# Domain-wise attention in fp32: T and values as 64x64 quarter products, x in batched transfers, the input permuted by transfers

### Which function is being tuned?

```python
keys = jnp.einsum('bfe,eo->bfo', inputs, W_key)
values = jnp.einsum('bfe,eo->bfo', inputs, W_Value)
Wq = W_Query_domains[idx]                      # (B, 64, 64), by domain
querys = jnp.einsum('bfe,beo->bfo', inputs, Wq)
q, k, v = (a.reshape(b, f, H, HD) for a in (querys, keys, values))
scores = jnp.einsum('bihd,bjhd->bhij', q, k) / np.sqrt(HD).astype(np.float32)
attn = jax.nn.softmax(scores, axis=-1)
out = jnp.einsum('bhij,bjhd->bihd', attn, v).reshape(b, f, e)
out = out + jnp.einsum('bfe,eo->bfo', inputs, W_Res)
out = jax.nn.relu(out)
mean = jnp.mean(out, axis=-1, keepdims=True)
var = jnp.mean(jnp.square(out - mean), axis=-1, keepdims=True)
out = (out - mean) * jax.lax.rsqrt(var + EPS) * gamma + beta   # gamma, beta by domain
```

### Which lines change?

- T: instead of two products of a 128x128 block-diagonal weight with 250 columns, four of 64x64 quarters, one for each pair of row half r and column half e. Quarter (r, e) makes head r^e of sample e. The two quarters off the diagonal read a copy of x with the halves exchanged (`xsw`). T lies in two banks (`ps_t2`), a bank for each r; `a_sb` and `a_tab` no longer hold zeros, and `wres`, `wv` and `perm_id` follow the new order of the heads.
- Values: for each pair two products with 64 rows and 50 weight columns, on opposite quarters, instead of one with the block-diagonal x. The second sample's values start at partition 64, and so `vbd` and the turned softmax rows have 114 rows, with zeros between; ScalarE copies each half by its own rows instead of scaling all rows by a mask.
- Softmax rows stand at a pitch of 64 in `e_sb`, 50 of them used.
- `xbd` and `xsw` are loaded in three batches for each pass (2, 2 and 1 chunks), the first one ahead of its pass, instead of two transfers a chunk.
- The permutation of the gathered input is done by two transfers instead of a copy on ScalarE; the gather is issued one place earlier. The input is turned in three lumps, through one bank.
- The order on TensorE within a chunk is now: turned softmax rows, attention times values, scores, T, values, results turned back, residual; the input's lumps stand after scores and at the end. (The diff shows what was moved there at its new place alone.)

```diff
-XT_LUMPS = [(0, 5), (5, 5)]
+XT_LUMPS = [(0, 4), (4, 3), (7, 3)]
 BK_LUMPS = [(0, 3), (3, 3), (6, 4)]
+X_LOADS = [(0, 2), (2, 4), (4, 5)]
+X_LOAD_OF = [0, 0, 1, 1, 2]
 BUF3 = [0, 1, 2, 0, 1]
...
-        ps_t, ps_s, ps_pt, ps_v, ps_y, ps_bk = (
+        ps_s, ps_pt, ps_v, ps_y, ps_bk, ps_xt = (
             ctx.enter_context(nc.psum_tensor(n, [P, 512], F32))
-            for n in ("ps_t", "ps_s", "ps_pt", "ps_v", "ps_y", "ps_bk"))
-        ps_xt = ctx.enter_context(nc.psum_tensor("ps_xt", [P, 2, 512], F32))
-        a_banks = [(ps_xt[:, 0, :], ps_xt[:, 1, :]), (ps_y, ps_bk)]
+            for n in ("ps_s", "ps_pt", "ps_v", "ps_y", "ps_bk", "ps_xt"))
+        ps_t2 = ctx.enter_context(nc.psum_tensor("ps_t2", [P, 2, 512], F32))
+        ps_t = ps_t2[:, 0, :]
+        a_banks = [(ps_t2[:, 1, :], ps_xt), (ps_y, ps_bk)]
...
         xbd = sb("xbd", [P, U, PC, 2, F])
-        a_sb = sb("a_sb", [P, U, H, 2, E])
+        xsw = sb("xsw", [P, U, PC, F])
+        a_sb = sb("a_sb", [P, U, H, E])
         t_sb = sb("t_sb", [P, 3, PC, H, F])
...
+            def load_x(t, g):
+                lo, hi = X_LOADS[g]
+                p0 = chunk(t, lo) % (U * ITS * 2) * PC
+                for s in range(2):
+                    mine, other = slice(s * E, (s + 1) * E), slice((1 - s) * E, (2 - s) * E)
+                    px = bass.ds(p0, (hi - lo) * PC)
+                    sp.dma_start(xbd[mine, lo:hi, :, s, :].rearrange("p u q j -> p (u q) j"), xt[mine, px, :]
+                                 ).then_inc(xb_in[g], 16)
+                    sp.dma_start(xsw[mine, lo:hi, :, :].rearrange("p u q j -> p (u q) j"), xt[other, px, :]
+                                 ).then_inc(xb_in[g], 16)
             def body(t, on):
                 for u in range(U):
                     if "front" in on:
...
                         c = chunk(t, u)
                         ge(sp, S["t_mm"], c - 4)
                         d = sp.value_load(gdom[0:1, bass.ds(c, 1)], min_val=0, max_val=D - 1)
-                        sp.dma_start(a_sb[:, u, :, :, :].rearrange("p h s e -> p (h s e)"),
-                                     a_tab[:, bass.ds(d, 1), :, :, :].rearrange("p a h s e -> p (a h s e)")
+                        sp.dma_start(a_sb[:, u, :, :].rearrange("p h e -> p (h e)"),
+                                     a_tab[:, bass.ds(d, 1), :, :].rearrange("p a h e -> p (a h e)")
                                      ).then_inc(a_in[u], 16)
-                        if u == 0 and "xt_on" in on:
-                            sp.wait_ge(S["xt_ev"], t * 2)
-                        ge(sp, S["s_mm"], c - 4)
-                        ge(sp, S["v_mm"], c - 4)
+                    if "xt" in on and u == 0:
+                        sp.wait_ge(S["x_in"], (t + 1) * 32)
+                        sp.sem_inc(S["sp_go"], 1)
+                        ge(sp, S["xt_mm"], t * 3)
                         for s in range(2):
-                            r = slice(s * E, (s + 1) * E)
-                            sp.dma_start(xbd[r, u, :, s, :], xt[r, pairs(c), :]).then_inc(xbd_in[u], 16)
+                            sp.dma_start(xint[0:NP, :, s, :], xin[0:NP, s, :, :]).then_inc(S["xc_in"], 16)
                     if u == 0 and "bk" in on:
                         j = t - 11
...
                         sp.wait_ge(S["y_ev"], (j // ITS + 1) * (U * ITS))
                         sp.dma_start(yst[:, :, :], yt[:, bass.ds(j % ITS * FI, FI),
                                                       bass.ds(j // ITS % 2 * NP, NP)]).then_inc(S["y_in"], 16)
...
+                    if "front" in on and u == 1:
+                        ge(sp, S["v_mm"], (t - 5) * U - 1)
+                        load_x(t, 1)
+                    if "front" in on and u == 2:
+                        ge(sp, S["v_mm"], (t - 5) * U)
+                        load_x(t, 2)
+                    if "ahead" in on and u == 4:
+                        sp.wait_ge(S["xt_ev"], (t + 1) // ITS * (ITS * 3))
+                        sp.sem_inc(S["sp_go"], 1)
+                        if "front" in on:
+                            sp.wait_ge(S["v_mm"], (t - 5) * U + 2)
+                        load_x(t + 1, 0)
...
+                    if u == 1 and "x" in on:
+                        pool.wait_ge(S["xc_in"], (t + 1) * 32)
+                        x_list(t + 1)
+                    if u == 2 and "x" in on:
+                        gather_x(t + 1)
...
+            def x_out(t, g, on):
+                f0, nf = XT_LUMPS[g]
+                act.wait_ge(S["xt_mm"], t * 3 + g + 1)
+                if "lag" in on and g == 0:
+                    act.wait_ge(S["rt_mm"], (t - 5) * U)
+                    act.wait_ge(S["t_mm"], (t - 5) * U)
+                    for b in range(len(X_LOADS)):
+                        act.wait_ge(xb_in[b], (t - 5) * 64)
+                nc.scalar.activation(
+                    xt[:, bass.ds(t // ITS % 2 * NP, NP), bass.ds(t % ITS * FI + f0, nf)],
+                    ps_xt[:, 0:nf * NP].rearrange("p (f q) -> p q f", f=nf), ACT.Copy).then_inc(S["xt_ev"], 1)
...
-                    if "xt" in on and u == 1:
-                        act.wait_ge(S["x_in"], (t + 1) * 32)
-                        ge(act, S["xt_mm"], t * 2)
-                        nc.scalar.activation(xint[0:NP, :, :, :].rearrange("p f s e -> p s f e"), xin[0:NP, :, :, :],
-                                             ACT.Copy).then_inc(S["xc_done"], 1)
...
+                    if "xt" in on and u == 3:
+                        x_out(t, 0, on)
+                    if "xt" in on and u == 4:
+                        x_out(t, 2, on)
+                    if "front" in on:
+                        c, b = chunk(t, u), BUF3[u]
+                        act.wait_ge(S["t_mm"], c + 1)
+                        ge(act, S["s_mm"], c - AGO3[u] + 1)
+                        nc.scalar.activation(t_sb[:, b, :, :, :],
+                                             ps_t2[:, :, 0:HW_].rearrange("p r (q i) -> p q r i", q=PC),
+                                             ACT.Copy).then_inc(S["t_ev"], 1)
+                    if "xt" in on and u == 3:
+                        x_out(t, 1, on)
                     if lagged(on, u, 1):
                         c, b = chunk(t, u, 1), (u - 1) % U
-                        act.wait_ge(S["sub_done"], c + 1)
-                        nc.scalar.activation(e_sb[0:TOK, b, :], e_sb[0:TOK, b, :], ACT.Exp).then_inc(S["e_exp"], 1)
                         act.wait_ge(S["v_mm"], c + 1)
                         ge(act, S["av_mm"], c - 4)
                         for s in range(2):
+                            r = slice(s * E, s * E + F)
                             last = nc.scalar.activation(
-                                vbd[0:TOK, b, :, :, s, :],
-                                ps_v[0:TOK, 0:PC * E].rearrange("p (q h d) -> p q h d", q=PC, h=H),
-                                ACT.Copy, scale=vmask[0:TOK, s:s + 1])
+                                vbd[r, b, :, :, s, :],
+                                ps_v[r, 0:PC * E].rearrange("p (q h d) -> p q h d", q=PC, h=H), ACT.Copy)
                         last.then_inc(S["v_ev"], 1)
+                        act.wait_ge(S["sub_done"], c + 1)
+                        nc.scalar.activation(e_sb[0:TOK, b, :, 0:F], e_sb[0:TOK, b, :, 0:F], ACT.Exp
+                                             ).then_inc(S["e_exp"], 1)
...
+            def x_turn(t, g):
+                f0, nf = XT_LUMPS[g]
+                ge(pe, S["xt_ev"], t * 3 + g)
+                for f in range(nf):
+                    last = nc.tensor.transpose(ps_xt[:, f * NP:(f + 1) * NP],
+                                               xint[0:NP, f0 + f, :, :].rearrange("p s e -> p (s e)"),
+                                               ident[0:NP, 0:NP])
+                last.then_inc(S["xt_mm"], 1)
...
             def body(t, on):
                 j = t - 11
                 for u in range(U):
-                    if "front" in on:
-                        c = chunk(t, u)
-                        if u == 0 and "xt_on" in on:
-                            pe.wait_ge(S["xt_ev"], t * 2)
-                        pe.wait_ge(a_in[u], (t - 4) * 16)
-                        ge(pe, S["t_ev"], c)
-                        for h in range(H):
-                            last = nc.tensor.matmul(ps_t[:, h * HW_:(h + 1) * HW_],
-                                                    a_sb[:, u, h, :, :].rearrange("p s e -> p (s e)"),
-                                                    xt[:, pairs(c), :].rearrange("p q f -> p (q f)"),
-                                                    start=True, stop=True)
-                        last.then_inc(S["t_mm"], 1)
+                    if lagged(on, u, 3):
+                        c, b = chunk(t, u, 3), (u - 3) % U
+                        pe.wait_ge(S["e_norm"], c + 1)
+                        ge(pe, S["pt_ev"], c)
+                        e = e_sb[0:TOK, b, :, :].rearrange("p g j -> p (g j)")
```

(145 more changed lines are left out.)

14 lines of the change are left out of this document (5 added, 9 removed).

### What does the profiler show before the change?

One profiled execution on the slowest core, in us unless ns is written; L12 is line 12 of the kernel. 1 busy time (PEld: TensorE's weight loads), 2 busy tenths in 40 slices (PEclk: granted clock), 3 DMA queues, 4 the chain that ended last, 5 costly groups with the idle time before them and its releaser, 6 DMA issues.

```text
span 8421.7 us, 288439 instructions
## 1 busy us (share of the span) xinstructions
PE 8107.8 (96%) x91083; PEld 7204.0 (86%) x91083; DVE 6155.1 (73%) x10882; ACT 6153.4 (73%) x12245; POOL 6049.8 (72%) x6948
## 2 busy tenths in 40 slices
PE   6999999999999999999999999999999999999995
PEld 4888888888888888888888888888888888888884
DVE  5677777777777777777777777777777777777775
ACT  2777777777777777777777777777777777777773
POOL 1577777777777777777777777777777777777776
PEclk8999999999999999999999999999999999999997
DMA  1444444444444445444444444444444444444442
GB/s 46 109 132 134 132 133 132 134 132 135 131 135 130 134 132 135 131 134 132 133 133 132 133 132 132 132 133 132 134 131 134 132 134 132 133 132 134 132 126 78
DMA packets 1899855, 1080.88 MB, mean 128 GB/s; under 512 B 1600560, under 2 KB 1811896, under 8 KB 1899827
## 3 DMA queue, kind: packets, MB, share of 16 engines
q1 hardware_dynamic: 1783667, 639.34, 29.8%
q0 software_dynamic: 116160, 441.18, 18.0%
HBM read 238.21 MB, written 216.28 MB: 54 GB/s over the span
## 4 chain that ended last, share of the span: by engine, by line
PE 68%; DMA 12%; SPq 11%; issue 4%; ACT 3%; DVE 1%; POOL 1%; ACTq 0%; POOLq 0%; DVEq 0%
PE ps_t L731 15%; PE ps_s L773 12%; PE ps_y L742 11%; DMA a_sb<-a_tab 11%; PE ps_v L790 10%; PE ps_y L797 6%; PE ps_xt L754 5%; PE ps_pt L783 5%; SPq L275 5%; PE ps_bk L764 3%; SPq L282 3%; ACT xt L651 3%; SPq L264 2%; PE ps_y L695 0%; ACTq L651 0%
## 5 line engine op out<-in xcount | busy, mean ns | idle before, releaser
L356 POOL TENSOR_TENSOR e_sb<-e_sb,sm 100x500 f32<-100x500 f32 x1650 | 1850.2, 1121 | 1251.7 <-DVE sm L552 1243.4
L564 DVE TENSOR_REDUCE mx<-ps_s 100x10 f32<-100x500 f32 x1650 | 1115.2, 676 | 1538.4 <-PE ps_s L773 1426.0
L731 PE MATMUL ps_t<-xt,a_sb 128*128 (+1 forms) x6600 | 1695.2, 379 | 139.0 <-DMA a_sb<-a_tab 138.1
L773 PE MATMUL ps_s<-xbd,t_sb 128*100 128x100 f32 x16500 | 1777.9, 255 | 0.0
L790 PE MATMUL ps_v<-wv,xbd 128*100 128x64 f32 x16500 | 1678.8, 249 | 0.0
L773 PEld LDWEIGHTS ps_s<-xbd,t_sb 128*100 128x100 f32 x16500 | 1604.7, 168 | 37.6
L671 ACT ACTIVATE e_sb<-e_sb 100x500 f32<-100x500 f32 x1650 | 1022.6, 620 | 818.4 <-DVE e_sb L569 774.2
L790 PEld LDWEIGHTS ps_v<-wv,xbd 128*100 128x100 f32 x16500 | 1587.0, 168 | 0.0
L658 ACT ACTIVATE pt_sb<-ps_pt 100x500 f32<-100x500 f32 x1650 | 968.5, 587 | 818.7 <-PE ps_pt L783 735.1
L731 PEld LDWEIGHTS ps_t<-xt,a_sb 128*128 128x128 f32 x6600 | 1228.7, 190 | 387.6 <-issue 256.0
L742 PEld LDWEIGHTS ps_y<-pt_sb,vbd 100*64 100x64 f32 x33000 | 1095.5, 137 | 531.0 <-issue 529.8
(11 more groups left out here) (105 smaller groups left out, 9317.9 us busy)
## 6 DMA issues: line engine op xcount, KB each, us to landing
a_sb<-a_tab SPq DMA_DIRECT2D x1650, 128.0 KB, 2.1
xbd<-xt SPq DMA_DIRECT2D x3300, 62.5 KB, 2.2
yst<-yt SPq DMA_DIRECT2D x330, 625.0 KB, 4.0
xin<-in_x,x_idx POOLq DMA_INDIRECT x660, 3.9
out_y<-o_sb,o_idx POOLq DMA_INDIRECT x660
gb_sb<-gb_scratch,g_idx POOLq DMA_INDIRECT x330, 3.8
xt<-in_w_q SPq DMA_DIRECT2D x1, 128.0 KB, 3.0
g_tab<-gdom_scratch SPq DMA_DIRECT2D x5, 6.4 KB
```

Of the source, the lines that this page charges most:

```text
L356: nc.gpsimd.tensor_tensor(v, v, r, ALU.mult).then_inc(S["e_norm"], 1)
L564: nc.vector.tensor_reduce(out=mx[0:TOK, b, :], in_=sv, axis=AX_X, op=ALU.max).then_inc(S["max_done"], 1)
L731: last = nc.tensor.matmul(ps_t[:, h * HW_:(h + 1) * HW_], a_sb[:, u, h, :, :].rearrange("p s e -> p (s e)"), xt[:, pairs(c), :].rearrange( ...
L773: last = nc.tensor.matmul(ps_s[0:TOK, q * TOK:(q + 1) * TOK], t_sb[:, BUF3[b], q, :, :].rearrange("p h i -> p (h i)"), xbd[:, b, q, :, :]. ...
```

### What were the times without the change?

| | before |
|---|---|
| time, median of 3 runs | 8415.51 us (8414.46 to 8424.28) |
| time of the profiled execution | 8423.83 us, span 8421.7 us |
| TensorE busy (PE) / weight load (PEld) | 8107.8 us (96%) / 7204.0 us (86%) |
| VectorE / ScalarE / GpSimd busy | 6155.1 / 6153.4 / 6049.8 us (73 / 73 / 72%) |
| share of the DMA engines' time, queue q1 (SyncE) / q0 (GpSimd) | 29.8% / 18.0% |
| chain that ended last | PE 68%, DMA 12%, SyncE's queue 11%, issue 4%, ACT 3% |
| mean granted clock of TensorE, as a share of full speed | 0.989 |

### Did it help?

New time over old: 1.180, so slower.

The changed kernel takes 9933.04 us (median, 9929.79 to 9943.29), the one before 8419.90 us beside it: ratio 1.180, 95% interval 1.178 to 1.182. It is slower by 1513 us.

A forecast was written before the change was run, and what follows sets the result against it. The prediction took TensorE to bound the kernel (busy 8107.8 of 8421.7 us). Shorter T and values save 970 us, earlier loads most of a 133 us wait, giving about 7310; 40 back makes 7350, range 6950 to 8050.

The forecast's parts named there:

- a copy that lay off the path: ScalarE's permuting copy of the gathered input: ScalarE loses it, and the prediction gave it no time in the sum.
- the earlier loads: Loads of x issued earlier: said to take most of T's 133 us wait for a transfer.
- The quarter products: T in quarters without zeros, values in halves side by side: T from 0.84 to 0.5 us, values 0.85 to 0.6.
- two at a time: Case for T on TensorE: only two quarters run at once, which keeps T at 0.84 us a chunk.
- The strongest other side: Strict order on TensorE: only neighbours overlap, T grows to 1.04 us, values stay 0.85, about 8610 us; slower 0.13.
- The price of changing between products: Switching between tilings on TensorE, together with the other engines beginning to hold it up: 40 us back.
- 0.59 us a chunk: Saving on TensorE from T at 0.5 and values at 0.6 us: 970 us in all.
- 4.2 us a chunk: TensorE's expected time a chunk after the change; other engines, at 3.7, then begin to hold it up.

### Why was the prediction wrong?

The forecast was 7350 us, faster; measured were 9933 us, slower by 1513 us.

**The main cause** is that the permutation moved from ScalarE to two transfers of 125 rows a pass, and that 125 rows are spread over few DMA engines. They moved at 90 GB/s, against 245 with 126 rows and 288 with 128; at about 18 GB/s for one engine these are the rates of five, 14 and 16 engines, each the largest divisor of the row count up to 16. In each pass SyncE was held for 3.9 us in issuing them and for 3.2 us more in issuing the result transfer behind them (0.63 us before), so that the next A matrices, without which TensorE can't go on, were issued 8.9 us after the permuting began. TensorE waited 1466 us in all for A matrices (133 us before), and after such a gap, 3.40 us in the pass that was read, it ran for a while at a granted clock of 0.50, the level of 1.2 GHz (mean over the span 0.901 instead of 0.989). With 128 rows permuted and nothing else altered the changed kernel took 8268 us, with 126 rows 8345 us. So the three missing rows cost 1665 us; of the 1669 us between the profiled spans 1173 are idle time of TensorE and 496 slower work. With the permutation back on ScalarE, and the gather one place later, it took 8424 us. The rest of the change, then, gains nothing over the 8414 us of the kernel before when ScalarE permutes, and 146 us when transfers of 128 rows do. The permuting transfers of 125 rows alone, put into the kernel before, made it 12384 us in one run; there a wait of SyncE for the turned input, just ahead of them, adds to the loss.

The Trainium skill, on the page "DMA: Bandwidth & Descriptors", section "Why a DMA increments its semaphore by 16 and not by 1", states this rule: a transfer issued from such a queue uses the largest number of engines up to 16 that divides the slowest dimension of both patterns. By that rule 125, 126 and 128 rows use 5, 14 and 16 engines, and the measured rates agree with that to within 3%.

**The step that failed** is the place that the prediction gave to the permuting transfers. It said that ScalarE loses a copy that lay off the path, and that the earlier loads take away most of T's wait for A matrices. It added up TensorE's work and never SyncE's: the transfers stand in its sum at nothing, both what they take on that queue and what stands behind them. In the kernel before the copy did lie off the path (TensorE waited 21 us for it in all); the transfers that replaced it were put on the path, ahead of the A matrices, and cost the 1665 us. The wait for A matrices didn't shrink either: it was 133 us, and even with 128 rows it is 240.

**The quarter products** behaved about as forecast. For T it had said 0.5 us in place of 0.84, for the values 0.6 in place of 0.85; the chain shows 0.58 and 0.55. More than two quarters of T run at once: two at a time, at the 0.21 us a record of the full products, would have kept 0.84. The strongest other side that it named, the quarters serialised to 1.04 us and a time of 8610 us, had the direction right and the reason wrong. The Trainium skill, on the page "TensorEngine Tiling (Array Packing)", section "Key Properties", says that different tiles can load weights and multiply in parallel; this trace agrees with that by its 0.58 us.

**What else was mis-sized.** Without the trouble of the 125 rows the kernel takes 8268 us and is still 918 above 7350.

- The price of changing between products. The prediction put it, together with the other engines' holding up TensorE, at 40 us. T, values and residual save 0.62 us a chunk and attention times values takes 0.02 more. But the first wide product (100 weight columns or more) behind narrow ones (64 or 50) takes 0.17 to 0.20 us longer. That was so once a chunk before, behind attention times values (scores at 1.05 us instead of 0.88, or a lump of three turned results at 0.52 instead of 0.33), and now it is so a second time, behind the values (turned results, or the residual at 0.62 instead of 0.42). Of 0.59 us a chunk about 0.4 are left, some 680 us of 970. Why it takes longer was not tried.
- With 128 rows a regular pass takes 23.16 us, and every fifth one about 28.3, where every pass took about 24.7 before: in the fifth SyncE waits for the last of a block's turned input, and A matrices come late again (the 240 us, with the slow clock behind them). That extra of about 5.2 us in 66 blocks is some 340 us.
- In a regular pass TensorE also waits 0.43 us for ScalarE to free the input's single bank and 0.20 us for VectorE, about 210 us in 330 passes.

These three come to about 840 of the 918 us. This is an account from the traces, not from runs that remove each part. The prediction's 4.2 us a chunk, from which it argued that the other engines begin to matter, doesn't follow from its sum either: 7310 us over 1650 chunks are 4.43.

### What carries over to other kernels?

Before work is moved from an engine to a transfer, add up the issuing queue as one adds up an engine, and ask what stands behind the new transfer in order. Count the rows of a transfer: 125 rows ran at 31% of the rate of 128, and three rows that nobody reads were worth 1665 us. An idle gap on a busy TensorE is paid for twice, once in waiting and once in the slower clock behind it: here 1173 and 496 us.

### What was not expected of the hardware?

- The issue of a transfer isn't of a fixed length: the same result transfer took 0.63 us to issue on a free queue and 3.19 us behind transfers that five engines were working off.
- One DMA engine moved about 18 GB/s in runs of 256 bytes, nearly alike for 5, 14 and 16 engines at work (18.0, 17.5, 18.0).
- Four 64x64 fp32 quarters of 250 columns took 0.58 us on the chain, where two full products of 250 columns took 0.84.
- The first wide product behind narrow ones (64 or 50 weight columns) took 0.17 to 0.20 us longer than the same product elsewhere: scores 1.05 us instead of 0.88, a lump of three turned results 0.52 instead of 0.33.
